# Projection and attention in one program: the QKV products of later batches beside the first iteration's row maxima

## Chip, core and metric

One core of a Trainium2 chip runs the whole kernel. The metric is the device time of one execution in microseconds (us). Engines: PE (TensorE), DVE (VectorE), ACT (ScalarE), POOL (GpSimd) and SP (SyncE, which here only issues transfers). Each engine runs its own instructions in program order; semaphores connect them.

## What is computed

Two post-layernorm layers on x of shape (4, 1024, 128). The change touches the first step, causal attention with 16 heads of 8 columns and a linear position term:

```python
qkv = x @ W_qkv.T                                   # x: (4, 1024, 128)
q, k, v = jnp.split(qkv, 3, axis=-1)                # 16 heads of 8
scores = jnp.einsum('bhqd,bhkd->bhqk', q, k) * scale - slopes * rel
weights = jax.nn.softmax(jnp.where(causal_mask, min, scores), axis=-1)
out = jnp.einsum('bhqk,bhkd->bhqd', weights, v)     # then W_o, residual, layernorm
```

After it come a ternary-weight FFN, a gated scan, and a mixture of eight experts with one chosen per token, each with residual and layernorm.

## The kernel before

**Projection** (`project`, a block of its own). The tokens are cut into eight tiles of 512, two per batch. Per tile PE makes three products in fp32: queries and keys with the columns of W_qkv in the partitions (L338), and values with the tokens in the partitions (four pieces of 128, L342). Scores are later made in bf16, so queries and keys are each split into three bf16 parts that add up to fp32: ACT copies the product twice, as fp32 (L360) and as the high part (L361); DVE subtracts (L378) and casts the rest to the mid part (L380); POOL subtracts once more for the low part (L325). ACT also copies the values (L364). SP stores the parts of a batch to HBM (L300, `qk_parts`), 128 partitions by 3 parts by 1024 tokens for each of queries and keys, since the heads' rows have to be gathered into other partitions. The parts lie in a buffer for two batches (`rows.part`, in the memory of `probs`), so batch 2 waits in ACT until batch 0 is stored, and batch 3 until batch 1.

**Rows of an iteration** (`ScoreRows.load`). Attention runs over 16 iterations; iteration i takes batch i // 4 and the four heads of group i % 4. The parts lie by pairs of heads, so that a group's rows are 32 of the 128 partitions. Loading an iteration is fourteen transfers: for each of two halves of the partitions, three runs of parts for queries and for keys (L256; 96, 64 and 32 KB) and the key rows with the position term (L259). Buffers for four iterations exist; one-rows (L241), `mask` and `eye` are constants.

**Attention** (`attend`, a second block, which starts when every engine has left the first). For each iteration the row maxima come first: 36 chunks (`CHUNK_LIST`) of score products in a ring of three banks `ps_ring`; PE writes a chunk (L590 for the mask, L594), DVE reduces it (L722). DVE joins the maxima (L730), PE turns them (L602), DVE makes two bf16 rows of the shift (L738, L740), and SP writes them into the query rows of the iteration (L518, eight transfers of 2 KB). Then come 12 steps of scores (PE L609), exp (ACT L708), masks (POOL L572) and value products (PE L626). Within an iteration the maxima of the next two are spread over the steps. Ahead of iteration 0 stand all its own 36 maxima and the first 24 of iteration 1 (`ring.early`), with no step beside them. SP issues the constants of buffers 1 to 3, the loads of iterations 1 and 2, then iteration 0's shift rows.

Of the kernel before, what the change touches and what calls it, by code (L numbers as in the profile page):

```python
# [1 line left out]

# [6 lines left out]
F32 = mybir.dt.float32  # L9
# [7 lines left out]
P = 128  # L17
# [10 lines left out]
QUAD = 4  # L28
# [167 lines left out]
class ScoreRows:  # L196
# [3 lines left out]
    def __init__(self, nc, ctx, n):  # L200
# [10 lines left out]
        self.parts_out, self.OUTS = [sem("parts_out0"), sem("parts_out1")], 2 * 16  # L211
        self.const_in, self.CONST_IN = [sem("const_in0"), sem("const_in1")], (4 * 16, 2 * (AHEAD - 1) * 16)
        self.heads_in, self.HEADS_IN = [sem(f"heads_in{u}") for u in range(AHEAD)], 2 * (2 * len(RUNS) + 1) * 16

    def wait_parts(self, eng):

        for stored in self.parts_out:
            eng.wait_ge(stored, 16 + BATCH // 2 * self.OUTS)
# [16 lines left out]
    def load_constants(self, sp, buffers):  # L235
        if 0 in buffers:
            sp.dma_start(self.mask[:, :, :], self.n.ins["mask"]).then_inc(self.const_in[0], 16)
            sp.dma_start(self.eye[:, :], self.n.ins["eye"]).then_inc(self.const_in[min(buffers)], 16)
        for u in buffers:
            for a in range(2):  # L240
                sp.dma_start(self.queries[u][self.of(a, PART_ROWS, MAX_ROWS), :, :],  # L241
                             self.n.ins["one_rows"]).then_inc(self.const_in[min(buffers)], 16)

    def load(self, sp, i, u):

        b, g = i // QUAD, i % QUAD
        for a in range(2):
            first = 0
            for k, count in RUNS:
                to = self.of(a, first * HDIM, (first + count) * HDIM)  # L250
                for which, rows, parts in ((0, self.queries, slice(0, count)), (1, self.keys, slice(k, k + 1))):
                    src = self.n.parts[which, parts].rearrange("s b (g a d r) t -> a b g s d (r t)", g=QUAD, a=2, r=2)
                    src = src[a, bass.ds(b, 1), bass.ds(g, 1)].rearrange("b g s d t -> (b g s) d t")
                    if which == 1:
# [3 lines left out]
            src = self.n.ins["key_rows"].rearrange("(g r a) n t -> g a n r t", g=QUAD, a=2)[bass.ds(g, 1), a]  # L258
            sp.dma_start(self.keys[u][self.of(a, PART_ROWS, ROWS), :, :],  # L259
                         src.rearrange("g n r t -> (g n) r t")).then_inc(self.heads_in[u], 16)  # L260


def project(nc, n, rows):


    with ExitStack() as ctx:
# [3 lines left out]
        xt = [rows.spare(which, AHEAD - 1) for which in range(2)]  # L270
        wqkv = sb("wqkv", [P, 3, P], F32)

        full, rest = ([rows.spare(c, u).rearrange("p (w n) -> p w n", w=2) for c in range(CHUNKS)] for u in (1, 2))
        part = rows.part
        ps = ctx.enter_context(nc.psum_tensor("ps_qkv", [P, CHUNKS, 3, GROUP], F32))
        w_in, ones_set = sem("qkv_w_in"), sem("ones_set")
        x_in = [sem("x_in0"), sem("x_in1")]
        projected, copied, rested, split = sem("projected"), sem("copied"), sem("rested"), sem("split")
        parts_out, OUTS = rows.parts_out, rows.OUTS

        FREE = 2
        block = ctx.enter_context(nc.Block())

        def groups(body):

            for i in range(BATCH // 2):
                for u in range(2):
                    for c in range(CHUNKS):
                        body(CHUNKS * (2 * i + u) + c, i, u, c)

        @block.sync
        def _(sp):
            def load(b):
                sp.wait_ge(projected, 3 * CHUNKS * b + 3)
                sp.dma_start(xt[b % 2][:, :], n.ins["x_t"][:, b * SEQ:(b + 1) * SEQ]).then_inc(x_in[b % 2], 16)

            def store(b):
                sp.wait_ge(split, 2 * (FREE + CHUNKS * b) + 2 * CHUNKS)
                for which in range(2):
                    sp.dma_start(n.parts[which, :, b, :, :].rearrange("s p t -> p s t"),  # L300
                                 part[:, b % 2, which, :, :]).then_inc(parts_out[b % 2], 16)

            load(0)
            sp.dma_start(wqkv[:, :, :], n.ins["wqkv"]).then_inc(w_in, 16)
            load(1)
            rows.load_constants(sp, (0,))
            for b in range(2):
                load(b + 2)
                store(b)
            sp.wait_ge(parts_out[0], 16 + OUTS)  # L310
            rows.load(sp, 0, 0)
            for b in range(2, BATCH):
                store(b)

        @block.gpsimd
        def _(pool):
            ones = n.values[:, :, :].rearrange("p t (h c) -> p t h c", h=HEADS)[:, :, :, HDIM:VCOLS]
            pool.memset(ones, 1.0).then_inc(ones_set, 1)
            pool.sem_inc(split, 2 * FREE)

            def body(t, i, u, c):
                for which in range(2):
                    _, mid, low = (part[:, u, which, p, c * GROUP:(c + 1) * GROUP] for p in range(PARTS))
                    pool.wait_ge(rested, 4 * t + 2 * which + 2)
                    pool.tensor_tensor(low, rest[c][:, which, :], mid, ALU.subtract).then_inc(split, 1)  # L325
            groups(body)

        @block.tensor
        def _(pe):
            pe.sem_inc(projected, 3 * CHUNKS * FREE - 3 * CHUNKS + 3)  # L330
            pe.wait_ge(w_in, 16)

            def body(t, i, u, c):
                if c == 0:
                    pe.wait_ge(x_in[u], 16 * i + 16)
# [1511 lines left out]
```

## Time and profile before

| | us |
|---|---|
| median of three runs (1010.78 to 1015.98) | 1014.79 |
| the profiled execution | 1010.79 |
| its span, first to last instruction | 1009.1 |
| PE busy in it | 900.7 |
| DVE busy | 779.3 |
| ACT busy | 576.8 |
| POOL busy | 306.4 |

Attention starts inside the second of the page's forty slices of 25 us. In a timeline row the first number is the start in us, the second how long the row lasts, and the bracket says how long the engine had been idle and what released it. Busy times are shares of the whole span; for a change at the start of the program the stretches at the start have to be read.

### The profile page before, as it was taken

To read this page: it belongs to the slowest core of one execution; us is meant where nothing else is said; L and a number is where in the kernel's file an instruction comes from. 1 tells how busy PE (TensorE), PEld (TensorE's weight loads), DVE (VectorE), ACT (ScalarE), POOL (GpSimd) and SP (SyncE) were. 2 spreads that over 40 slices of the span, in tenths; PEclk is the share of its full clock that TensorE was granted. 3 is DMA by queue.
4 is the path that set the end of the run, shared out by engine and by line. 5 is a ranking of instruction groups with operands and counts; after the bars stand their busy time and mean duration, and the time that the engine had idled before them with its cause. 6 is when DMAs were issued, how large, how long until landed. Compare 5 with 4: busy or idle time off the path is not lost. (4 is left out here: it accounts for less than half of the span.)

```text
span 1009.1 us, 20171 instructions
## 1 busy us (share of the span) xinstructions
PE 900.7 (89%) x6753; PEld 548.3 (54%) x6753; DVE 779.3 (77%) x2045; ACT 576.8 (57%) x896; POOL 306.4 (30%) x445
## 2 busy tenths in 40 slices
PE   7489999999999999999759799999999988599992
PEld 4223333333333333332137588888887866499992
DVE  5798999999999999998643877877778657357775
ACT  4304777777777777777735564555554632266660
POOL 6501222222222222223313333243343330403334
PEclk9656999999999999999959999999999999899996
DMA  4610101111010101123020400000200000322210
GB/s 158 223 70 34 35 33 32 34 33 32 30 32 33 32 29 33 34 69 110 1 64 11 178 11 22 11 22 32 95 22 10 13 22 1 101 70 73 78 49 30
DMA packets 31718, 50.48 MB, mean 50 GB/s; under 512 B 7608, under 2 KB 21304, under 8 KB 31232
## 3 DMA queue, kind: packets, MB, share of 16 engines
q1 hardware_dynamic: 28768, 42.38, 12.9%
q0 software_dynamic: 2848, 6.79, 2.0%
q8 instruction: 59, 0.97, 0.4%
q14 instruction: 43, 0.35, 0.1%
HBM read 33.69 MB, written 15.19 MB: 48 GB/s over the span
## 5 line engine op out<-in xcount | busy, mean ns | idle before, releaser
L708 ACT ACTIVATE probs<-ps_score 128x1024 f32<-128x1024 f32 (+3 forms) x384 | 292.0, 813 | 159.7 <-PE ps_score L609 157.1
L722 DVE TENSOR_REDUCE block_max<-ps_ring 128x1 f32<-128x512 f32 (+2 forms) x576 | 359.6, 683 | 26.8 <-PE ps_ring L594 22.2
L609 PE MATMUL ps_score<-q_rows,k_rows 53*128 53x512 bf16 (+3 forms) x768 | 200.1, 333 | 19.0 <-ACT probs L708 9.3
L572 POOL TENSOR_SCALAR_AFFINE_SELECT probs<-probs 128x256 f32<-128x256 f32 x256 | 105.6, 416 | 342.4 <-ACT probs L708 338.6
L594 PE MATMUL ps_ring<-k_rows,q_rows 51*128 51x128 bf16 (+2 forms) x1280 | 186.7, 277 | 0.4
L626 PE MATMUL ps_out<-probs,v_quad 128*16 128x512 f32 (+3 forms) x1536 | 163.2, 497 | 0.7 <-POOL probs L572 0.5
L609 PEld LDWEIGHTS ps_score<-q_rows,k_rows 53*128 53x128 bf16 x768 | 58.8, 94 | 129.8 <-DVE block_max L722 57.4
L1170 PE MATMUL ps_pair<-x_t,upper_parts 128*128 128x512 f32 x288 | 94.7, 416 | 5.4 <-DVE x_t L1414 4.9
L594 PEld LDWEIGHTS ps_ring<-k_rows,q_rows 51*128 51x128 bf16 x1280 | 74.1, 97 | 23.4 <-DVE block_max L722 12.8
L1615 PE MATMUL expert_ps_z<-expert_x_t,expert_gate_w 128*128 128x128 f32 x624 | 82.2, 280 | 0.4 <-ACT expert_x_t L1657 0.4
L1615 PEld LDWEIGHTS expert_ps_z<-expert_x_t,expert_gate_w 128*128 128x128 f32 x624 | 77.8, 196 | 0.7 <-ACT expert_x_t L1657 0.7
L1135 POOL TENSOR_TENSOR hid_b<-unsplit,hid_b 128x512 fp32r<-128x512 f32 x32 | 42.1, 1316 | 106.5 <-ACT hid_b L1307 106.5
L1170 PE MATMUL ps_hid<-hid_a,upper_parts 128*128 128x512 f32 x256 | 66.3, 407 | 3.6 <-ACT hid_a L1286 2.3
L1132 POOL TENSOR_TENSOR hid_a<-last_slots,hid_a 128x512 fp32r<-128x512 f32 x32 | 40.7, 1283 | 90.0 <-ACT hid_a L1286 90.0
L1170 PEld LDWEIGHTS ps_pair<-x_t,upper_parts 128*128 128x128 f32 x288 | 55.1, 194 | 19.5 <-issue 7.2
L590 PE MATMUL ps_ring<-mask 128*128 128x512 bf16 x128 | 53.2, 416 | 12.1 <-DMA k_rows<-in_key_rows 10.1
L1170 PE MATMUL ps_hid<-hid_b,upper_parts 128*128 128x512 f32 x256 | 61.5, 396 | 0.6 <-POOL hid_b L1135 0.4
L1582 POOL DMA_INDIRECT out<-expert_normal,expert_out_ids x36 | 34.4, 957 | 85.5 <-DVE expert_normal L184 73.9
L1170 PEld LDWEIGHTS ps_hid<-hid_a,upper_parts 128*128 128x128 f32 x256 | 47.6, 188 | 19.2 <-issue 4.0
L1705 DVE TENSOR_TENSOR expert_hid_t<-expert_ps_z,expert_gelu 128x512 f32<-128x512 f32 x39 | 27.0, 692 | 39.9 <-PE expert_ps_z L1615 38.7
L626 PEld LDWEIGHTS ps_out<-probs,v_quad 128*16 128x16 f32 x1536 | 25.4, 94 | 57.0 <-issue 56.1
L590 PEld LDWEIGHTS ps_ring<-mask 128*128 128x128 bf16 x128 | 12.4, 97 | 79.5 <-DVE block_max L722 43.9
(180 smaller groups left out, 1334.6 us busy)
## 6 DMA issues: line engine op xcount, KB each, us to landing
qk_parts<-probs SPq DMA_DIRECT2D x8, 768.0 KB, 5.6
sb_e<-in_e SPq DMA_DIRECT2D x2, 2048.0 KB, 10.4
expert_rows<-slots SPq DMA_DIRECT2D x31, 129.0 KB, 2.1
q_rows<-qk_parts SPq DMA_DIRECT2D x32, 96.0 KB
k_rows<-qk_parts SPq DMA_DIRECT2D x32, 96.0 KB
q_rows<-qk_parts SPq DMA_DIRECT2D x32, 64.0 KB
k_rows<-qk_parts SPq DMA_DIRECT2D x32, 64.0 KB
q_rows<-shift SPq DMA_DIRECT2D x128, 2.0 KB
```

Source lines behind the costliest of these rows:

```text
L572: pool.affine_select(out=tile, in_=tile, compare_op=ALU.is_ge, fill=0.0, base=0, pattern=[[0, 2], [1, P]], channel_multiplier=-1).then_inc ...
L590: pe.matmul(ps_ring[:, bank, :].rearrange("p (o k) -> p o k", o=len(blocks)), mask[:, 0, :], later, start=True, stop=False)
L594: last = pe.matmul(ps_ring[:, bank, m * width:(m + 1) * width], rows.query(u, j, MAX_ROWS, slice(qb * P, (qb + 1) * P)), rows.key(u, j, MA ...
L609: made = pe.matmul(ps_score[:, j, span(s):GROUP], rows.key(u, j, ROWS, slice(kb * P, (kb + 1) * P)), rows.query(u, j, ROWS, slice(c * GROU ...
L626: last = pe.matmul(ps_out[32 * j:32 * j + VCOLS, span(s):GROUP], v_quad[u % 2][:, kb, j * VCOLS:(j + 1) * VCOLS], probs[:, s % (LAG + 1), ...
L708: act.activation(probs[:, s % (LAG + 1), 2 * pair:2 * pair + 2, span(s):GROUP], ps_score[:, 2 * pair:2 * pair + 2, span(s):GROUP], ACT.Exp ...
L722: dve.tensor_reduce(out, ps_ring[:, bank, :].rearrange("p (m k) -> p m k", k=width), axis=AX.X, op=ALU.max).then_inc(ring_free, 1)
L1132: pool.tensor_tensor(hid_a[:, 1, m, :], gated[:, m % 2, :], hid_a[:, 0, m, :].bitcast(F32), ALU.subtract).then_inc(gated_split, 1)
L1135: pool.tensor_tensor(hid_b[:, 1, m, :], unsplit[:, m % 2, :], hid_b[:, 0, m, :].bitcast(F32), ALU.subtract).then_inc(hid_split, 1)
L1170: last = pe.matmul(out, (upper, lower)[weight][k][at], x[part], start=start and i == 0, stop=stop and i == len(parts) - 1)
L1582: pool.indirect_dma_start(n.out[:, :], bass.IndirectOffsetOnAxis(to[:, k:k + 1], 0), rows_out[:, k, :], None).then_inc(scattered, 16)
L1615: last = pe.matmul(ps_z[:, u % 2, side, k * P:(k + 1) * P], gate_w[:, u % 2, side, k * P:(k + 1) * P], x_t[:, u % 2, :], start=True, stop= ...
```

## The change

Projection and attention become one block. `project` becomes a class `Project` whose steps are issued from inside `attend`'s engine programs; its products use the banks of `ps_score` and `ps_out`, which attention needs only later.

- Tiles 0 to 3 (`SPLIT`): ACT makes the high part and both mid parts and copies the values; DVE subtracts from the PSUM bank directly, and makes the key's low part; POOL makes the query's low part. Tiles 4 to 7: ACT copies the full product as well (seven copies), and POOL makes all four subtractions. The key goes ahead of the query. The query's weights are scaled once on DVE. ACT runs an `Exp` on one column first, which loads its table.
- PE makes the products of tiles 0 to 4 and two of tile 5, then iteration 0's maxima; one of the remaining seven products stands after maxima 8, 12, ... 32.
- SP stores the first 32 partitions of batch 0, then loads half of iteration 0; ACT loads the other half after tile 3. Then SP stores the rest of batch 0 and batch 1, loads iteration 1, and stores batches 2 and 3. After the last parts ACT loads iteration 2. Iteration 0's shift rows are issued half by SP and half by ACT.
- `wait_parts` of SP and ACT now wait for four semaphores, one per batch; PE waits for an iteration's constants with its first maximum; DVE clears `ps_out` in the middle of the early maxima.

```diff
@@ class ScoreRows
-    def load(self, sp, i, u):
+    def load(self, sp, i, u, halves=range(2), stored=None):
         b, g = i // QUAD, i % QUAD
-        for a in range(2):
+        for a in halves:
+            src = self.n.ins["key_rows"].rearrange("(g r a) n t -> g a n r t", g=QUAD, a=2)[bass.ds(g, 1), a]
+            sp.dma_start(self.keys[u][self.of(a, PART_ROWS, ROWS), :, :],
+                         src.rearrange("g n r t -> (g n) r t")).then_inc(self.heads_in[u], 16)
+        if stored is not None:
+            sp.wait_ge(stored, self.OUTS)
+        for a in halves:
             first = 0
...
+class Project:
+    SPLIT = 4
+    TILES = CHUNKS * BATCH
...
+    def bank(self, which, t):
+        return self.ps_score[:, 2 * (t % 2) + which, :]
+    def full(self, which, t):
+        return self.left[which][:, 1, :]
+    def remains(self, which, t):
+        return self.left[which][:, t % 2 if t < self.SPLIT else 0, :]
+    def wait_parts(self, eng, b):
+        for which in range(2):
+            eng.wait_ge(self.low[which], CHUNKS * (b + 1))
+            eng.wait_ge(self.mid[which], CHUNKS * (b + 1))
...
+    def products(self, pe, t):
+        b, c = t // CHUNKS, t % CHUNKS
+        x = self.xt[b % 2][:, c * GROUP:(c + 1) * GROUP]
+        if t == 0:
+            pe.wait_ge(self.w_in, 16)
+        if c == 0:
+            pe.wait_ge(self.x_in[b % 2], 16 * (b // 2 + 1))
+        for which in (1, 0):
+            if t == 0 and which == 0:
+                pe.wait_ge(self.w_scaled, 1)
+            if t >= 2:
+                pe.wait_ge((self.rest if t - 2 < self.SPLIT else self.high)[which], t - 1)
+            pe.matmul(self.bank(which, t), self.wqkv[:, which, :], x, start=True, stop=True).then_inc(self.made[which], 1)
+            yield
+        if t:
+            pe.wait_ge(self.values_taken, t)
+        for k in range(GROUP_TILES):
+            last = pe.matmul(self.ps_out[:, k * P:(k + 1) * P], x[:, k * P:(k + 1) * P], self.wqkv[:, 2, :],
+                             start=True, stop=True)
+        last.then_inc(self.values_made, 1)
+        yield
+
+    def on_act(self, act, tiles):
+        for t in tiles:
...
+            for which in (1, 0):
+                act.wait_ge(self.made[which], t + 1)
+                if t >= self.SPLIT:
+                    act.wait_ge(self.low[which], t)
+                    act.activation(self.full(which, t), self.bank(which, t), ACT.Copy)
+                act.activation(self.part(which, t, 0), self.bank(which, t), ACT.Copy).then_inc(self.high[which], 1)
+
+            def cut(which):
+                act.wait_ge(self.rest[which], t + 1)
+                act.activation(self.part(which, t, 1), self.remains(which, t), ACT.Copy).then_inc(self.mid[which], 1)
+
+            if t < self.SPLIT:
+                cut(1)
+            act.wait_ge(self.values_made, t + 1)
...
+            if t >= self.SPLIT:
+                cut(1)
+            cut(0)
...
+    def on_dve(self, dve):
+        dve.wait_ge(self.w_in, 16)
+        dve.tensor_scalar(self.wqkv[:, 0, :], self.wqkv[:, 0, :], float(HDIM) ** -0.5, None, ALU.mult).then_inc(self.w_scaled, 1)
+        for t in range(self.SPLIT):
+            self.make_rest(dve, t, 1)
+            self.make_rest(dve, t, 0)
+            self.make_low(dve, t, 1)
+
+    def on_pool(self, pool):
+        for t in range(self.SPLIT):
+            self.make_low(pool, t, 0)
+        for t in range(self.SPLIT, self.TILES):
+            self.make_rest(pool, t, 1)
+            self.make_rest(pool, t, 0)
+            self.make_low(pool, t, 1)
+            self.make_low(pool, t, 0)
...
@@ attend, sync
-            rows.load_constants(sp, range(1, AHEAD))
-            for i in range(1, AHEAD - 1):
-                load(i, i)
-            store_shift(0, 0, NCHUNKS)
+            project.load(sp, 0)
+            sp.dma_start(project.wqkv[:, :, :], n.ins["wqkv"]).then_inc(project.w_in, 16)
+            project.load(sp, 1)
+            rows.load_constants(sp, (0,))
+            project.load(sp, 2)
+            project.wait_parts(sp, 0)
+            project.store(sp, 0, slice(0, P // QUAD), project.first_out)
+            rows.load(sp, 0, 0, (0,), project.first_out)
+            project.store(sp, 0, slice(P // QUAD, P), rows.parts_out[0])
+            store_batch(1)
+            project.load(sp, 3)
+            rows.load_constants(sp, (1,))
+            rows.load(sp, 1, 1, stored=rows.parts_out[0])
+            store_batch(2)
+            store_batch(3)
+            project.wait_made(sp, BATCH - 1)
+            rows.load_constants(sp, (AHEAD - 2, AHEAD - 1))
+            store_rows(sp, 0, NCHUNKS, range(QUAD // 2))
             rows.wait_parts(sp)
@@ attend, gpsimd
+            project.on_pool(pool)
+            pool.wait_ge(project.values_taken, CHUNKS * BATCH)
@@ attend, tensor
-            pe.wait_ge(rows.const_in[0], rows.CONST_IN[0])
-            pe.wait_ge(cleared, 1)
+            products = itertools.chain(*(project.products(pe, t) for t in range(project.TILES)))
+            for _ in range(3 * (project.SPLIT + 1) + 2):
+                next(products)
             for r in range(NCHUNKS):
                 find_max(0, 0, r, r, r % RING)
+                if r >= 8 and r % 4 == 0:
+                    next(products, None)
             turn_max(0, NCHUNKS, NCHUNKS % RING)
...
+            for which in range(2):
+                pe.wait_ge(project.high[which], project.TILES)
+            pe.wait_ge(cleared, 1)
@@ attend, scalar
-            act.wait_ge(cleared, 1)
+            act.wait_ge(table_set, 1)
+            act.activation(table_in[:, :], table_in[:, :], ACT.Exp)
+            project.on_act(act, range(project.SPLIT))
+            rows.load(act, 0, 0, (1,), project.first_out)
+            project.on_act(act, range(project.SPLIT, project.TILES))
+            project.wait_parts(act, BATCH - 1)
+            rows.load(act, 2, 2)
+            store_rows(act, 0, NCHUNKS, range(QUAD // 2, QUAD))
@@ attend, vector
-            dve.memset(ps_out[:, :], 0.0).then_inc(cleared, 1)
+            project.on_dve(dve)
...
                 find_max(1, 1, r, NCHUNKS + 1 + r, (NCHUNKS + 1 + r) % RING)
+                if r == ring.early // 2:
+                    dve.wait_ge(project.values_taken, project.TILES)
+                    dve.memset(ps_out[:, :], 0.0).then_inc(cleared, 1)
```

## Rows read from the trace of the kernel before

**Rows 1.** The page: span, and the granted clock in forty slices.

```profile
span 1009.1 us, 20171 instructions
PEclk9656999999999999999959999999999999899996
```

**Rows 2.** Stretches: start:end, length, busy us per engine, granted clock, DMA share, GB/s.

```profile
core 0: us, PE busy (x) PEld busy (x) DVE busy (x) ACT busy (x) POOL busy (x), PEclk, DMA share, GB/s
0.00:44.40 44.40, 24.98 (x96) 15.05 (x97) 28.87 (x33) 21.60 (x41) 28.00 (x24) 0.88 0.54 189
44.40:68.30 23.90, 21.34 (x88) 6.82 (x88) 22.31 (x37) 0.00 (x0) 0.00 (x0) 0.50 0.30 109
68.30:84.50 16.20, 14.90 (x64) 5.00 (x65) 15.12 (x27) 0.00 (x0) 0.00 (x0) 0.50 0.15 51
```

**Rows 3.** Timeline of the projection: table load, batch 0's end, and the first maximum.

```profile
7.38 1.28 ACT L360 ACT_TABLE_LOAD   x1 [7.38 <-PE ps_qkv L338]
...
16.73 1.53 POOL L325 TENSOR_TENSOR probs<-k_rows,probs 128x512 bf16<-128x512 f32 x1 [0.36 <-DVE probs L380]
...
18.29 0.94 SPq L300 DMA_DIRECT2D qk_parts<-probs  x2
...
24.32 1.15 POOL L325 TENSOR_TENSOR probs<-k_rows,probs 128x512 bf16<-128x512 f32 x1 [0.36 <-DVE probs L380]
24.73 0.60 ACT L360 ACTIVATE q_rows<-ps_qkv 128x512 f32<-128x512 f32 x1 [4.80 <-DMA qk_parts<-probs]
...
44.41 0.59 PE L590 MATMUL ps_ring<-mask 128*128 128x512 bf16 x1 [10.14 <-DMA k_rows<-in_key_rows]
```

**Rows 4.** Timeline from the first maximum to the first score, merged.

```profile
43.31 5.38 SPq L241 DMA_DIRECT2D q_rows<-in_one_rows  x6
...
45.65 22.59 DVE L722 TENSOR_REDUCE block_max<-ps_ring 128x4 f32<-128x512 f32 x36 [1.66 <-PE ps_ring L594]
...
69.67 6.67 SPq L518 DMA_DIRECT2D q_rows<-shift  x8
70.01 12.47 DVE L722 TENSOR_REDUCE block_max<-ps_ring 128x4 f32<-128x512 f32 x20 [0.37 <-PE ps_ring L594]
...
84.48 0.60 PE L609 MATMUL ps_score<-q_rows,k_rows 53*128 53x512 bf16 x1
```

**Rows 5.** Groups by form, 0 to 44 us: busy, mean ns, idle before.

```profile
L325 POOL TENSOR_TENSOR probs<-q_rows,probs 128x512 bf16<-128x512 f32 x8 | 12.3, 1533 | 11.2 <-DVE probs L380 11.2
...
L361 ACT ACTIVATE probs<-ps_qkv 128x512 bf16<-128x512 f32 x16 | 9.9, 618 | 0.0
```

**Rows 6.** Transfers: page (median us to landing), and SP's timeline, six loads of iteration 1.

```profile
qk_parts<-probs SPq DMA_DIRECT2D x8, 768.0 KB, 5.6
...
expert_rows<-slots SPq DMA_DIRECT2D x31, 129.0 KB, 2.1
...
48.73 0.73 SPq L256 DMA_DIRECT2D q_rows<-qk_parts  x1
...
52.06 0.35 SPq L256 DMA_DIRECT2D k_rows<-qk_parts  x1
```

**Rows 7.** Timeline: two query and key products (two instructions each) at half and full clock.

```profile
27.43 3.34 PE L338 MATMUL ps_qkv<-k_rows,wqkv 128*128 128x512 f32 x4 [4.06 <-ACT values L364]
...
31.50 1.88 PE L338 MATMUL ps_qkv<-k_rows,wqkv 128*128 128x512 f32 x4
```

**Rows 8.** PE's last row of tile 3 (timeline), and granted clock in half-us stretches.

```profile
22.31 1.05 PE L342 MATMUL ps_qkv<-wqkv,q_rows 128*128 128x128 f32 x8
...
26.50:27.00 0.50, 0.00 (x0) 0.00 (x0) 0.47 (x3) 0.50 (x2) 0.00 (x0) 0.82 1.01 385
...
30.00:30.50 0.50, 0.50 (x2) 0.25 (x1) 0.50 (x1) 0.00 (x0) 0.50 (x1) 0.77 1.01 352
```

**Rows 9.** PE's timeline: score products that begin step 4, then an iteration or its step 4.

```profile
95.32 0.39 PE L609 MATMUL ps_score<-q_rows,k_rows 53*128 53x512 bf16 x1
...
113.04 0.39 PE L609 MATMUL ps_score<-q_rows,k_rows 53*128 53x512 bf16 x1
...
121.32 0.39 PE L609 MATMUL ps_score<-q_rows,k_rows 53*128 53x512 bf16 x1
...
139.31 0.39 PE L609 MATMUL ps_score<-q_rows,k_rows 53*128 53x512 bf16 x1
```

More of the change, by code:

```diff
@@ L278, in project @@
[L278 to L326, printed above, removed]
@@ L371, in _ @@
-        @block.vector
-        def _(dve):
-            def body(t, i, u, c):
-                for which in range(2):
-                    high, mid, _ = (part[:, u, which, p, c * GROUP:(c + 1) * GROUP] for p in range(PARTS))
-                    left = rest[c][:, which, :]
-                    dve.wait_ge(copied, 3 * (FREE + t) + which + 1)
-                    dve.tensor_tensor(left, full[c][:, which, :], high, ALU.subtract).then_inc(rested, 1)
-                    dve.wait_ge(rested, 4 * t + 2 * which + 1)
-                    dve.tensor_copy(mid, left).then_inc(rested, 1)
-            groups(body)
+        self.n, self.rows, self.ps_score, self.ps_out = n, rows, ps_score, ps_out
@@ new lines, in __init__ @@
+        self.xt = [rows.spare(which, AHEAD - 1) for which in range(2)]
+        self.left = [rows.spare(which, AHEAD - 2).rearrange("p (v n) -> p v n", v=2) for which in range(2)]
+        self.wqkv = sb("wqkv", [P, 3, P], F32)
+        self.w_in, self.w_scaled, self.ones_set = (sem(k) for k in ("qkv_w_in", "q_w_scaled", "ones_set"))
+        self.x_in = [sem("x_in0"), sem("x_in1")]
+        self.made, self.high, self.rest, self.mid, self.low = (
+            [sem(f"{k}_made_{w}") for w in "qk"] for k in ("product", "high", "rest", "mid", "low"))
@@ new lines, in make_rest, with make_low @@
+    def make_rest(self, eng, t, which):
+        eng.wait_ge(self.high[which], t + 1)
+        if t < self.SPLIT:
+            if t >= 2:
+                eng.wait_ge(self.low[which], t - 1)
+            full = self.bank(which, t)
+        else:
+            eng.wait_ge(self.low[which], t)
+            full = self.full(which, t)
+        eng.tensor_tensor(self.remains(which, t), full, self.part(which, t, 0), ALU.subtract).then_inc(self.rest[which], 1)
+    def make_low(self, eng, t, which):
+        eng.wait_ge(self.mid[which], t + 1)
+        eng.tensor_tensor(self.part(which, t, 2), self.remains(which, t), self.part(which, t, 1),
+                          ALU.subtract).then_inc(self.low[which], 1)
@@ L498, in attend, with store_rows @@
         raw["win_t"] = [raw_win[:, :]]
+        def store_rows(eng, u, number, heads):
+            eng.wait_ge(ring_free, number + 1)
+            for j in heads:
+                for p in range(2):
+                    r = MAX_ROWS + p
+                    dst = rows.queries[u][rows.of(j % 2, r, r + 1), j // 2, :]
+                    eng.dma_start(dst.rearrange("o (b q) -> o b q", b=SEQ_TILES),
+                                  shift[j * SEQ_TILES:(j + 1) * SEQ_TILES, p, :]).then_inc(shift_in, 16)
         @block.sync
```

109 lines of the change are left out of this document (43 added, 66 removed).

## Prediction

> **What bounds the kernel now.** I read the page first, to find the stretch that the change touches: span and clock line [rows 1] show PE busy nearly everywhere and the granted clock at half (1.2 GHz) in the second slice to the fourth. The diff touches only what stands ahead of attention's iteration 0, so the second view is the table of stretches [rows 2], cut at three events: PE's first maximum at 44.4 us, the end of iteration 0's maxima at 68.3, and PE's first score product at 84.5. From there on every iteration has a fixed order (26.3 us from one first score to the next [rows 9]) that the diff leaves alone. So the question is only by how much 84.48 us, the first score product [rows 4], moves, and whether the steps behind it run at another clock.
>
> The timeline then says who sets 84.48. In the projection [rows 3] POOL finishes batch 0's low parts at 18.26 and SP stores the batch at 18.29; ACT, which waits for that store because two batches share one buffer, gets on at 24.73. The block ends only when all four batches are stored, and PE's first maximum starts at 44.41 after 10.14 us of idleness, though only batch 0's heads are needed for it. From 44.41 to 68.24 DVE is the bound: 36 maxima in 22.59 us without a gap [rows 4], 0.63 us each; then the turn of the maxima (1.7 us) and 24 maxima of iteration 1, of which 20 take 12.47 us. The shift's rows go out on SP from 69.67 to 76.34 and are not late. From first maximum to first score: 84.48 - 44.41 = 40.1 us, of which nearly all is DVE's.
>
> **The change, part by part, in the order of the path.**
>
> (1) Batch 0's parts are ready earlier. ACT's table load of 1.28 us stood behind the first product [rows 3]; now it is issued ahead of any data, on an idle engine, and costs nothing. ACT still makes five copies per tile (0.62 us each [rows 5]), and the key comes first so that its chain starts before the query's product. Followed copy by copy, POOL's last subtraction for batch 0 ends near 15.8 us instead of 18.26. The subtraction takes 1.53 us beside DVE's work and 1.15 alone [rows 3, 5]; between these the end is 15.5 to 15.9. I take 15.8. DVE's new scaling of the query's weights (128 columns) hides behind the key's product.
>
> (2) Only a quarter of batch 0 (32 of 128 partitions, two transfers of 192 KB) is stored before iteration 0's loads. A whole batch took 24.73 - 18.29 = 6.4 us; a 129 KB transfer lands in 2.1 us and a 768 KB one in 5.6 [rows 6]. I take 3.3, nearer the smaller size: 19.1 us.
>
> (3) The loads of iteration 0 are shared: six on SP, and seven with the key rows on ACT. Six such loads on SP go out between 48.73 and 52.41 [rows 6], 0.62 us each. SP is done at 22.8. ACT has tiles 2 and 3 to copy first and starts at about 20; it is done at 24.4. With 2.1 us to land that is 26.5, and SP's stores of the rest of batch 0 and of batch 1 (2.75 MB) are issued from 22.8 on and run beside ACT's last loads. I add 1.0: iteration 0's heads are in at 27.5 us (26 to 31). Nothing else holds PE's first maximum, as PE's products of tiles 0 to 5 end near 23, as they do now [rows 8]. So the first maximum moves from 44.4 to 27.5: 16.9 us gained, the main term.
>
> (4) The 40.1 us stay, as DVE's maxima are the same, plus DVE's clearing of the score output that moves in among the early maxima (0.5 us). New among them: seven of PE's remaining products, one after every fourth maximum from the ninth. PE may be two banks ahead of DVE, 1.26 us, less its own time for a maximum. At half clock that is 21.34 busy us [rows 2] by 36, so 0.59: slack 0.65. A product takes 1.67 us at half clock and 0.94 at full [rows 7]. At half clock each product stops DVE for about 1.0 us, 7 to 8 us in all; at full clock PE needs half of 0.59 for a maximum and the product fits in, 0 us. Which clock holds? PE will have been idle 4 us, and in the trace of before the clock had fallen 3.4 us after the last product of batch 1 (end 23.36, change in the half-us row 26.50 [rows 8]), so I expect the maxima to start at half. Through 40 us of maxima alone, with PE waiting for DVE in each, it never rose. But with the four-pass products it rose 2.8 us after their start at 27.43 [rows 7, 8]. Products that leave PE no gap should raise it after two or three: I take 2.5 us (0 to 8).
>
> (5) The later tiles (4 to 7) put seven copies on ACT and four subtractions on POOL per tile, at 1.15 to 1.53 us each: 4.6 to 6.1 us of POOL per tile, while PE passes a tile's products in 12 maxima (7.6 us). So POOL keeps up, and the last parts are ready some 2 us after the last maximum (27.5 + 1.3 + 22.6 + 2.5 = 53.9): 55.9. Behind that wait on ACT are queued fourteen loads for iteration 2 and half of the shift's rows, and the first score waits for these rows. Fourteen loads at 0.53 are 7.4 us, four rows at 6.67/8 us [rows 4] are 3.3, and 2.1 to land: 68.7. The maxima end PE's other wait at 27.5 + 40.1 + 0.5 + 2.5 = 70.6. So the rows are covered, by only 1.9 us; uncovered they would cost what they are late. SP's own queue (two stores, four constant rows at 5.38/6 = 0.9 us [rows 4], its four shift rows) is done earlier. On DVE, behind the wait for the values, stand twelve early maxima; the last values are copied before the last maximum of iteration 0. POOL's copy of iteration 0's values and its masks now queue behind its last subtraction at 55.9, and PE's scores behind a wait for the last high parts; both are needed only after 70. Cost taken: 0 (0 to 4).
>
> (6) Clock in iteration 0. Its first four steps took 95.32 - 84.48 = 10.8 us at half clock; the same four in iteration 1, at full, 121.32 - 113.04 = 8.3 [rows 9]. If the products have raised the clock and the early maxima hold it, 2.6 us come back. I take it whole (0 to 2.6).
>
> **Sum.** First score at 70.6 instead of 84.48 is 13.9 us, and 2.6 from the clock: 16.5. The profiled execution took 1010.79 us (span 1009.1), so 994.3. The median of the runs shown is 4.0 us above that execution, so by it 998.3; I put the forecast between, at 996.
>
> **Rivals.** *The clock stays at half* through the whole prologue (chance 0.20). For it: 40 us of maxima at 0.50 [rows 2]. Against: the rise within 3 us of products. Then the products cost 7.5, the first score is at 75.6, and nothing comes back: 8.9 gained, 1002 us.
>
> *The second queue saves no issue time* (0.15). All hardware transfers of before are issued by SP, so no row shows two queues at once. If descriptors were made for one queue at a time, the thirteen loads of (3) would go out in 8.1 us and SP's store between them, heads in at 30.2, and after the last parts 18.5 us of issues would stand in one line before the last shift row: 58.6 + 18.5 + 2.1 = 79.2 as first score, 7.9 us gained with the clock, 1003 us. The Trainium skill ("Perfetto Trace Analysis", section "DMA Instruction — HWDGE (DVE, Sync)") says this: the descriptor generator is shared by the sequencers and locked while it makes one transfer's descriptors. No run here shows it yet.
>
> *The heads' priority ends at the queue* (0.08): the 2.75 MB of stores share the transfer engines evenly with ACT's loads, which then land with them, 7 us after 22.8 at the 385 GB/s of [rows 8], near 31: 3 us less gain, 997 to 998.
>
> *Slower:* ACT is a slow issuer (0.05). It has 25 transfers to issue on the path: 7 before the first maximum and 18 before the first score. With d us each the first score stands at 52.6 + 25 d (20 + 7d + 2.1 to the heads, 26.4 to the last maximum, 2 to the last parts, 18 d, 2.1). It equals 87.1, no gain, at d = 1.38; above that the kernel is slower. At d = 2.0 it is 102.6: 15.5 us lost, 1026 us. SP's own, 0.62 with idle transfer engines and 0.9 under load [rows 4, 6], speak against it.
>
> **How the numbers follow.** The forecast's own case has 0.52, ending between 990 (clock full from the first maximum on and heads in at 26.5: 20 us off 1010.8) and 1000. The two rivals at 1002 and 1003 reach 1007 with the offset of the median; together with the third that holds over 8 in 10. About 0.5%, 5 us, is what a measurement of this kernel can tell. All cases but the last lie more than that below 1014.8; with some weight for what I have not seen: faster 0.91, same 0.04, slower 0.05.
>
> **What the profile after would show.** First maximum at 27.5 (step 3; if near 31, the rivals on the queues); DVE's 36 maxima 25 us from first to last (step 4; 30 if the clock stays); the first score product directly behind the last early maximum and not behind a shift row (step 5); granted clock 1.00 at the first score (step 6); iterations from the second on of equal length as before. The prediction is wrong if PE waits for copies of ACT between the maxima, or if the first score comes after 75.

## The result, and the profile after

The forecast of 996 us was wrong, with its sign. The changed kernel takes 1020.75 us (median of six runs, 1014.03 to 1023.67) against 1013.50 for the kernel before (six runs): ratio 1.007, interval 1.0048 to 1.0091, so 0.7% slower. Its profiled execution took 1019.26 us.

The page after, span and granted clock, beside [rows 1]:

```profile
span 1017.5 us, 20169 instructions
PEclk9575999999999999999969999999999998799997
```

The timeline after, rows of several engines in order of time, answers to [rows 3, 4]: start, length, engine, line, operation, count, idle time before and what ended it.

```profile
0.81 1.28 ACT L750 ACT_TABLE_LOAD   x1 [0.81 <-PEq L1908]
15.49 0.81 SPq L319 DMA_DIRECT2D qk_parts<-probs  x2
18.77 0.87 SPq L264 DMA_DIRECT2D q_rows<-qk_parts  x1
22.40 0.52 SPq L264 DMA_DIRECT2D k_rows<-qk_parts  x1
23.28 0.31 ACTq L264 DMA_DIRECT2D k_rows<-qk_parts  x1
34.09 0.58 PE L644 MATMUL ps_ring<-mask 128*128 128x512 bf16 x1 [11.70 <-DMA k_rows<-qk_parts]
42.38 2.48 DVE L789 TENSOR_REDUCE block_max<-ps_ring 128x1 f32<-128x512 f32 x4 [1.45 <-PE ps_ring L648]
54.59 7.02 DVE L789 TENSOR_REDUCE block_max<-ps_ring 128x1 f32<-128x512 f32 x11 [0.39 <-PE ps_ring L648]
67.84 3.20 SPq L531 DMA_DIRECT2D q_rows<-shift  x4
71.21 6.87 DVE L789 TENSOR_REDUCE block_max<-ps_ring 128x2 f32<-128x512 f32 x11
72.16 0.34 ACTq L264 DMA_DIRECT2D k_rows<-qk_parts  x1
72.54 3.03 ACTq L531 DMA_DIRECT2D q_rows<-shift  x4
88.02 0.59 PE L644 MATMUL ps_ring<-mask 128*128 128x512 bf16 x1 [11.22 <-DMA q_rows<-shift]
88.54 0.61 PE L663 MATMUL ps_score<-q_rows,k_rows 53*128 53x512 bf16 x1
```

Two waits for transfers stand out. ("The heads" are the query and key rows of iteration 0, which PE's first maximum needs.) The last load of iteration 0 was issued by 23.6 us (row 23.28), and PE's first maximum started at 34.09: 10.3 us ahead of [rows 3], not 16.9. And DVE was done with the early maxima at 78.08, but the first score product stood at 88.54, 4.06 us later than in [rows 4]: PE waited for shift rows that ACT had issued by 75.57, 12.4 us before.

The stretches after, with the columns of [rows 2]: from the first maximum, the early maxima, the wait, iteration 0's first four steps, and two cuts out of the wait.

```profile
34.00:61.60 27.60, 24.09 (x120) 10.87 (x120) 22.45 (x36) 15.10 (x28) 16.87 (x15) 0.76 0.28 105
61.60:78.10 16.50, 14.29 (x61) 4.60 (x61) 15.83 (x29) 0.00 (x0) 1.80 (x3) 0.58 0.42 150
78.10:88.50 10.40, 0.48 (x1) 0.10 (x1) 0.00 (x0) 0.00 (x0) 0.00 (x0) 0.50 0.16 65
88.50:99.00 10.50, 10.50 (x61) 3.68 (x60) 7.58 (x13) 5.52 (x8) 3.25 (x8) 0.53 0.04 16
82.00:84.00 2.00, 0.00 (x0) 0.00 (x0) 0.00 (x0) 0.00 (x0) 0.00 (x0) 0.50 0.13 53
84.00:86.00 2.00, 0.00 (x0) 0.00 (x0) 0.00 (x0) 0.00 (x0) 0.00 (x0) 0.50 0.13 51
```

The last two rows carry the explanation. Only the loads of iterations 2 and 3 and the rows are on the way then, no engine works, and still the share of the 16 transfer engines is 0.13, as much as two of them, moving 51 to 53 GB/s where [rows 8] show 385. The trace's packets say the same: from 82 to 86 us two are in flight at once for 3.75 us of the four. Nothing else is there to slow these loads, and the small shift rows stand behind them in ACT's queue.

**Where the 25.0 us went** (1019.26 less the 994.3 that the sum gave for the profiled execution). At the first score 88.54 - 70.6 = 17.9: the heads 6.6 us late (34.1 for 27.5), the maxima up to the end of the early ones 0.9 longer (44.0 for 43.1), the wait for shift rows 10.4. Then 2.6 that the clock should have brought, less 1.1 made up in attention: some 19.5 at attention's last copy (504.12 us against 501.14 before). The other 5.4 lie behind attention, in code that the change does not touch.

### The profile page after: what moved, and what is told of

The parts are those of the page before. It is cut to its first block and busy times, and to the rows that moved or that the text cites. A ratio compares the mean times of both kernels' runs of the same rounds, so it can differ in the third digit from the quotient of the medians.

```text
span 1017.5 us, 20169 instructions
## 1 busy us (share of the span) xinstructions
PE 899.7 (88%) x6753; PEld 552.1 (54%) x6753; DVE 758.4 (75%) x2026; ACT 582.2 (57%) x905; POOL 305.9 (30%) x450
## 3 DMA queue, kind: packets, MB, share of 16 engines
q1 hardware_dynamic: 28325, 41.13, 12.4%
## 5 line engine op out<-in xcount | busy, mean ns | idle before, releaser
L648 PE MATMUL ps_ring<-k_rows,q_rows 51*128 51x128 bf16 (+2 forms) x1280 | 182.7, 273 | 1.1 <-DVE block_max L789 0.4
L1240 PE MATMUL ps_pair<-x_t,upper_parts 128*128 128x512 f32 x288 | 98.6, 431 | 5.2 <-DVE x_t L1484 4.9
L1240 PEld LDWEIGHTS ps_pair<-x_t,upper_parts 128*128 128x128 f32 x288 | 57.8, 203 | 19.8 <-issue 6.7
## 6 DMA issues: line engine op xcount, KB each, us to landing
sb_e<-in_e SPq DMA_DIRECT2D x2, 2048.0 KB, 10.5
```

Source lines behind the costliest of these rows:

```text
L648: last = pe.matmul(ps_ring[:, bank, m * width:(m + 1) * width], rows.query(u, j, MAX_ROWS, slice(qb * P, (qb + 1) * P)), rows.key(u, j, MA ...
L1240: last = pe.matmul(out, (upper, lower)[weight][k][at], x[part], start=start and i == 0, stop=stop and i == len(parts) - 1)
```

## The experiments

The theory after the comparison: **few engines.** A load of two or three parts occupies only two or three transfer engines, so iteration 0's loads land late and iteration 2's loads hold up the shift rows queued behind them. Rivals: ACT's queue or the shift rows are slow in themselves; the stores of batches 0 and 1 take the bandwidth from the heads; and, for the maxima, the length of the products. Ratios are to the kernel before, run in the same session; experiments with one run have none.

The marks of all profiles, in us. The last two columns show where a span comes from: attention proper (first score to the start of ACT's last copy of `ps_out`) and everything behind that copy.

| kernel | first maximum | first score | last copy | first score to last copy | last copy to the span's end |
|---|---|---|---|---|---|
| before | 44.41 | 84.48 | 501.14 | 416.7 | 508.0 |
| before_again | 44.92 | 85.00 | 501.49 | 416.5 | 511.0 |
| before_spread | 43.87 | 83.94 | 500.09 | 416.2 | 514.6 |
| changed | 34.09 | 88.54 | 504.12 | 415.6 | 513.4 |
| after_again | 34.17 | 90.34 | 505.55 | 415.2 | 507.5 |
| rows_first | 34.89 | 81.93 | 500.96 | 419.0 | 514.8 |
| rows_first_again | 35.62 | 82.45 | 502.52 | 420.1 | 507.6 |
| rows_on_sp | 33.89 | 83.07 | 499.32 | 416.3 | 513.5 |
| hold_stores | 33.15 | 93.67 | 510.24 | 416.6 | 513.3 |
| spread | 29.79 | 87.45 | 504.34 | 416.9 | 508.6 |
| spread_hold | 27.11 | 88.90 | 505.77 | 416.9 | 510.3 |
| spread_rows_first | 30.04 | 78.78 | 495.56 | 416.8 | 512.8 |
| spread_rows_first_warm | 29.70 | 84.71 | 498.86 | 414.2 | 512.6 |
| halved_products | 29.30 | 80.76 | 497.60 | 416.8 | 513.4 |

**1. The shift rows ahead of iteration 2's loads.**

```diff
-            rows.load(act, 2, 2)
             store_rows(act, 0, NCHUNKS, range(QUAD // 2, QUAD))
+            rows.load(act, 2, 2)
```

> ACT issues its half of iteration 0's shift rows ahead of iteration 2's loads instead of behind them; nothing else differs from the changed kernel, where the last shift row is issued at 75.6 us and the first score waits for it until 88.0. Theory A (the rows stand behind iteration 2's loads in ACT's queue, and those loads move on only a few of the sixteen transfer engines, so 0.8 MB take about 14 us): the first score comes directly behind the last early maximum, near 78.7 us, 9.8 us earlier; iteration 2's loads then land near 90 to 94 and may hold its first maximum at step 4 (about 89) for up to 5 us. Time 5 to 10 us below the changed kernel. Theory B (a shift row simply needs 12 us from issue to use): issued near 66, used from 78, the same. So this run tells whether the place in the queue decides at all; if the first score stays at 88, both are wrong and the wait is for SP's half.

Ratio 1.0036 (1.0006 to 1.0067). The rows' wait is gone, as expected, with the first score at 81.93 and not the 78.7 foreseen; the time did not follow. Timeline, the shift rows, the last early maxima, the first score and one row behind it:

```profile
66.81 4.32 ACTq L531 DMA_DIRECT2D q_rows<-shift  x4
71.84 3.58 SPq L531 DMA_DIRECT2D q_rows<-shift  x4
75.57 7.73 DVE L789 TENSOR_REDUCE block_max<-ps_ring 128x2 f32<-128x512 f32 x12
81.93 0.61 PE L663 MATMUL ps_score<-q_rows,k_rows 53*128 53x512 bf16 x1
93.03 0.39 PE L644 MATMUL ps_ring<-mask 128*128 128x512 bf16 x1 [1.73 <-DMA k_rows<-qk_parts]
```

The last row names the next to be late: the first maximum of iteration 2, at 93 us, waits for the loads that were moved behind the rows. In the table this kernel alone needs 419 to 420 us from first score to last copy, at least 2 more than any other, so attention ends where it did before. Reordering two slow things in one queue moves the wait; it does not remove it.

**2. All shift rows on SP**, `range(QUAD // 2)` there made `range(QUAD)` and ACT's call dropped.

> All eight shift rows of iteration 0 go out on SP, as before the change; ACT still loads iteration 2 at the same time. SP issues them from about 67.8 to 74.3 us. Theory A (only what stands ahead in the same queue counts, at half speed where the other queue uses the same transfer engines): landed by 76 to 79, first score 78.7 to 80. Theory B (12 us per row whatever the queue): first score at 86 to 87.

A single run: 1014.62 us.

```profile
72.27 6.00 SPq L531 DMA_DIRECT2D q_rows<-shift  x8
83.07 0.60 PE L663 MATMUL ps_score<-q_rows,k_rows 53*128 53x512 bf16 x1
```

Eight rows issued up to 78.27 were in by the time the early maxima ended, 82.98. That is 4.7 us behind the last issue: a row does not need 12 us by itself; what is ahead of it in its queue does that. Iteration 2's loads stay where they were in ACT's queue, and its first maximum, at 92.18 us, waits for no transfer. So in this one profile attention's last copy stands at 499.32 us, 1.8 ahead of the kernel before: the other queue takes away both waits without a faster load.

**3. One part per transfer.** The loads of two and three parts are cut so that each transfer has one part (8 partitions); the count of the semaphore follows.

```diff
-                to = self.of(a, first * HDIM, (first + count) * HDIM)
-                for which, rows, parts in ((0, self.queries, slice(0, count)), (1, self.keys, slice(k, k + 1))):
+                for s in range(count):
+                    to = self.of(a, (first + s) * HDIM, (first + s + 1) * HDIM)
+                    for which, rows, p in ((0, self.queries, s), (1, self.keys, k)):
```

> Order and queues as in the changed kernel; each load of two or three parts of a head group is cut into transfers of one part (8 partitions), 24 and two key rows per iteration instead of 12 and two. Theory A (a load of 24 partitions whose source has 3 parts outermost moves on 3 transfer engines, one of 2 parts on 2): an iteration's rows now land some 2 to 4 us after their last issue instead of 10; iteration 0's heads are in near 27 to 29 us instead of 34.0, and the shift rows 2 to 3 us after their issue, so the first score is near 73 to 76 instead of 88.5 and the time 12 to 15 us lower than the changed kernel's. Theory B: twice as many issues, rows 12 us after a later issue: first score at or above 85. A third, that the stores of 2.75 MB and not the loads' own shape hold iteration 0's heads: these stay near 34.

Ratio 0.9997 (0.9962 to 1.0033). Two stretches with these loads on the way, then the 36 maxima, and the first maximum:

```profile
78.00:80.00 2.00, 1.87 (x10) 0.57 (x8) 1.94 (x4) 0.00 (x0) 0.00 (x0) 0.50 0.50 152
82.00:84.00 2.00, 0.00 (x0) 0.00 (x0) 0.00 (x0) 0.00 (x0) 0.00 (x0) 0.50 0.53 112
31.00:64.80 33.80, 30.99 (x114) 13.21 (x111) 22.66 (x37) 14.52 (x28) 17.17 (x16) 0.50 0.35 117
29.79 0.59 PE L643 MATMUL ps_ring<-mask 128*128 128x512 bf16 x1 [6.87 <-DMA k_rows<-qk_parts]
```

The engines' share is 0.50 to 0.53, eight of them, at two to three times the rate, and the heads are in 4.3 us earlier. But the first score came at 87.45, not at 73 to 76: the clock stayed at half through all 36 maxima (33.8 us), and ACT's longer list of issues still ended with the shift rows, at 82.06. PE waited 6.29 us for those rows. This half of the expectation failed.

**4. SP holds the rest of batch 0's store until the heads are in**, without and with the cut loads (`sp.wait_ge(rows.heads_in[0], rows.HEADS_IN)` ahead of the second store).

> SP stores the rest of batch 0 only when iteration 0's rows are in. If the stores of 2.75 MB beside them hold the heads (the priority ends at the queue), iteration 0's first maximum comes at 26 to 28 us instead of 34.1. If the loads' own transfers take some 14 us (theory A), it comes at 31 to 33. ACT's tile 4 waits for the store of batch 0 and gets on 8 to 10 us later than in the changed kernel (35.6 us), so the later products and the whole time are later, by 3 to 8 us.

> One-part transfers, and SP stores the rest of batch 0 only when iteration 0's rows are in: with neither cause of their lateness. The first maximum came at 34.1 us in the changed kernel, 33.2 with the stores held, 29.8 with one-part transfers. If the shape of the loads is the main cause and the stores are the rest, it now comes at 25.5 to 27; if something else holds it (ACT's place in its program, the landing of the first quarter), it stays at 29 to 30. The time is no better, since tile 4 waits for the store that is held.

A single run each: 1025.29 and 1017.85 us. First maximum: 34.1 unedited, 33.2 with the hold, 29.8 with the cut, 27.1 with both.

```profile
33.15 0.59 PE L645 MATMUL ps_ring<-mask 128*128 128x512 bf16 x1 [11.21 <-DMA k_rows<-qk_parts]
39.33 0.60 ACT L354 ACTIVATE k_rows<-ps_score 128x512 f32<-128x512 f32 x1 [19.81 <-DMA qk_parts<-probs]
```

```profile
22.88 0.32 ACTq L263 DMA_DIRECT2D k_rows<-qk_parts  x1
27.11 0.59 PE L644 MATMUL ps_ring<-mask 128*128 128x512 bf16 x1 [5.17 <-DMA k_rows<-qk_parts]
```

The shape of the loads makes 4.3 to 6.0 us, the stores 0.9 to 2.7. The 0.9 is no clear effect: kernels whose program is the same up to there have their first maximum anywhere from 33.89 to 35.62 us in the table. The 2.7 goes beyond the scatter of the cut kernels (29.3 to 30.0), in one profile. Even with both, 3.9 us pass from the end of the last issue to the use, not 2.1. The hold itself is no gain: it delays batch 0's store, on which ACT's tile 4 waits because two batches share a buffer; that copy starts at 39.33 us after 19.81 of idleness instead of at 35.62, 3.7 later and not the 8 to 10 expected.

**5. Both remedies: one part per transfer, and the rows first.**

> Both mends together: one-part transfers, and ACT's shift rows ahead of iteration 2's loads. Theory A (two steps of the prediction failed: the rows of iteration 0 land late, and the shift rows stand behind iteration 2's loads): first maximum near 30 us as with one-part transfers alone, no wait of PE for a shift row, and the first score directly behind the last early maximum: at 74 us if the clock rises among the products as it did in the changed kernel (48 us), at 82 if it stays at half as it did with one-part transfers alone. Time 5 to 13 us below the changed kernel, 0.5 to 1% below before. Rival C (the shift rows are not what counts, since iteration 2's rows then come late and hold step 4 by the same time): PE waits 5 us or more for k_rows or q_rows at step 4 and the time is that of the kernel with one-part transfers alone, ratio to before 1.00.

1007.18 us, ratio 0.9922 (0.9896 to 0.9948): faster than both kernels.

```profile
63.66 4.24 ACTq L530 DMA_DIRECT2D q_rows<-shift  x4
67.98 4.57 SPq L530 DMA_DIRECT2D q_rows<-shift  x4
72.42 8.92 DVE L788 TENSOR_REDUCE block_max<-ps_ring 128x2 f32<-128x512 f32 x14
78.78 0.60 PE L662 MATMUL ps_score<-q_rows,k_rows 53*128 53x512 bf16 x1
```

The first score stands directly behind the early maxima, 5.7 us ahead of [rows 4], and 5.6 us are still there at the last copy. Neither of these two remedies alone gave this; experiment 2's queue gave 1.8 us of it without either.

**6. The cut loads in the kernel before**, to see whom the gain belongs to.

> The kernel before, with one-part transfers alone. There the rows of iteration 0 wait for the end of the projection's block anyway, and no shift row was late, so theory A expects no change: first maximum 43 to 45 us, first score 84 to 85, ratio 0.997 to 1.003. If the one-part transfers are worth 5 us by themselves, wherever they stand, the ratio is 0.995 or less, and the gain of the mended kernel is not the change's.

Ratio 0.9986 (0.9966 to 1.0006), first score 83.94, 0.5 to 1.1 us earlier than in the two profiles of before. By this profile at most about 1 of the 5.7 us of experiment 5 is the cut's own; the rest belongs to the merged program once its transfers land.

**7. Keep the clock up.** To experiment 5 are added six unread products ahead of the maxima, and an unread product after every fourth early maximum.

> As the one before, and PE gets products that nobody reads: six while it waits for iteration 0's rows and one after every fourth of the early maxima of iteration 1; PE's wait for the last high parts moves ahead of the early maxima. Theory D (the half clock makes each of the seven real products stop DVE for 1.45 us, where it is 0.3 at full, and costs 2.6 us in iteration 0's first four steps): clock 1.00 from the first maximum to the first score, 36 maxima in 24 to 25 us from first to last instead of 26 to 34, first score at 70 to 73 us, first four steps in 8.3 us instead of 10.8; time 3 to 10 us below the kernel without them. If the clock is not the cause of DVE's stops, the maxima take as long as without, and the added products (0.94 to 1.67 us each) make it slower.

Ratio 0.9974 (0.9954 to 0.9994), slower than experiment 5 by 5 us. Windows around the two points at which the clock fell, and two rows of DVE among the early maxima:

```profile
29.00:30.00 1.00, 0.30 (x1) 0.10 (x1) 0.00 (x0) 0.00 (x0) 0.00 (x0) 1.00 1.05 371
31.00:32.00 1.00, 0.75 (x6) 0.43 (x6) 1.00 (x3) 1.00 (x3) 0.05 (x1) 0.86 1.07 408
33.00:34.00 1.00, 1.00 (x6) 0.44 (x5) 1.00 (x2) 0.85 (x2) 1.00 (x2) 0.50 1.01 299
...
58.00:59.00 1.00, 0.00 (x0) 0.00 (x0) 1.00 (x3) 0.74 (x2) 0.70 (x1) 1.00 0.00 0
59.00:60.00 1.00, 0.31 (x1) 0.12 (x2) 0.60 (x2) 0.00 (x0) 1.00 (x2) 0.51 0.00 0
63.71 2.48 DVE L795 TENSOR_REDUCE block_max<-ps_ring 128x1 f32<-128x512 f32 x4 [1.85 <-PE ps_ring L647]
67.64 2.48 DVE L795 TENSOR_REDUCE block_max<-ps_ring 128x4 f32<-128x512 f32 x4 [1.44 <-PE ps_ring L647]
```

The added products did not hold the clock. They ended at 28.3, before the heads were in, PE was idle 1.40 us and again 0.63, and the half clock followed; it rose later and fell once more after the idle stretch at 58. So gaps were shortened, not closed, and whether a chain without any would keep the clock was not tried. What is shown is the price: at half clock an added product stopped DVE for 1.4 to 1.9 us. And what a full clock is worth behind them: from 84.7 to 95.0 us it was granted 1.00, and first score to last copy took 414.2 us, 2.6 less than experiment 5's.

**8. The products in halves**, one of 256 columns after every second maximum instead of one of 512 after every fourth, on experiment 5.

> On the kernel with one-part transfers and the shift rows first: each product is made in two halves of 256 columns, and a half stands after every second of iteration 0's maxima from the ninth, fourteen halves instead of seven whole products. Theory D (a product stops DVE because it is longer than what PE may run ahead of DVE, so at half clock 1.45 us each and 0.3 at full): a half at half clock (0.84 us) stops DVE for 0 to 0.4 us; 36 maxima take 24 to 28 us from first to last in place of 30.9, and the first score comes near 73 to 76 in place of 78.8. Time 2 to 5 us below the kernel with whole products. If PE's total work decides and not the length of a piece, the maxima take the same 30 to 31 us, and the time is the same.

Ratio 0.9940 (0.9915 to 0.9964), not told apart from experiment 5's.

```profile
30.50:64.10 33.60, 32.24 (x122) 15.26 (x119) 23.28 (x36) 14.63 (x28) 15.91 (x15) 0.50 0.36 122
```

Smaller pieces make smaller and more stops: 33.6 us at half clock against experiment 3's 33.8. So it is not a product's length, it is PE's total: 36 maxima of 0.59 and seven products of 1.67 are 32.9 us.

**9. Second profiles** of the kernel before, the changed one and experiment 1, unedited.

> The kernel before once more, unedited, for a second profile. In question is the stretch from the first score product to the end of the span, whose work the change does not touch: 1009.1 - 84.48 = 924.6 us in the first profile of before, 929.0 in that of the changed kernel, 930.8 in that of before with its loads cut. Theory R (this stretch scatters from one execution to the next, with the places of the half-clock stretches in the token layers): here it lies anywhere from 924 to 932, and the granted clock between 800 and 900 us differs from the first profile's 0.93. Rival M (the merged program lengthens it by some 4 us): 924 to 926 here.

> The changed kernel once more, unedited. First score: 88 to 89 again, with the shift rows last (both theories). From there to the end, theory R: anywhere from 924 to 932. Rival M: 928 to 930 again.

> The kernel with the shift rows ahead of iteration 2's loads once more, unedited: its first profile had the longest stretch behind the first score product, 933.9 us, though its first score stood 2.6 us earlier than that of before. First score 80 to 83 again. Theory R: 924 to 934, not tied to the first look. Rival M: 933 to 935, since the edit would be what lengthens it.

The first scores repeat within 2 us. From there to the span's end it took 927.5, 922.7 and 927.7 us: the rival's three ranges all missed, and theory R's held but for 922.7, which lies below its 924. Behind the last copy the changed kernel had 513.4 us and then 507.5, the kernel before 508.0 and 511.0, experiment 1 514.8 and 507.6. Windows from 860 to 880 and 880 to 900 us of the changed kernel's first profile, then of its second:

```profile
860.00:880.00 20.00, 15.31 (x80) 12.80 (x79) 11.98 (x51) 2.39 (x4) 7.83 (x8) 0.84 0.22 74
880.00:900.00 20.00, 12.82 (x93) 12.18 (x94) 3.37 (x8) 9.20 (x20) 3.83 (x4) 0.74 0.30 77
```

```profile
860.00:880.00 20.00, 10.98 (x73) 9.26 (x71) 10.97 (x47) 3.35 (x6) 8.88 (x10) 0.94 0.28 94
880.00:900.00 20.00, 17.70 (x133) 17.38 (x134) 4.86 (x13) 10.57 (x25) 2.77 (x3) 0.81 0.31 74
```

The same program takes up to 7 us more or less there, with the granted clock at 0.84 and 0.74 in one execution and 0.94 and 0.81 in the other. So a single profile's 5.4 us behind attention are no effect that can be read from it.

## Why the prediction was wrong, point by point

**The chain was read rightly; its transfers were not.** Steps 1 and 2 held: batch 0 is stored from 15.49 us (15.8 foreseen), the table load at 0.81 costs nothing, the first loads go out at 18.77 (19.1).

**Step 3 failed by its last term, "2.1 us to land".** Issue was nearly as priced: SP's six loads went out from 18.77 to 22.92, ACT's seven from 18.95 to 23.59. The 2.1 was [rows 6]'s figure for a 129 KB transfer of another kind, used for several loads in flight at once. From the end of the last issue to the use it was 10.5 us, for 2.1 and the 1.0 added for SP's stores; experiments 3 and 4 take 4.3 to 6.0 of it away with the shape of the loads and 0.9 to 2.7 with the stores beside them. The number was to be had from the trace of before: while loads of the same shape were in flight there, its stretch 70 to 72 us reads

```profile
70.00:72.00 2.00, 1.64 (x11) 0.63 (x10) 1.94 (x4) 0.00 (x0) 0.00 (x0) 0.50 0.14 53
```

two engines' worth again, 53 GB/s. The 768 KB of an iteration at that rate are some 15 us, an estimate; from the first issue to the use it was 34.09 - 18.77 = 15.3. The Trainium skill ("DMA: Bandwidth & Descriptors", section "Why a DMA increments its semaphore by 16 and not by 1") has the rule: a hardware transfer runs on the largest number of engines, up to 16, that divides the slowest dimension longer than one of both access patterns, and on the lowest-numbered ones. Loads whose first dimension is two or three parts would so use two or three, and one-part loads of 8 partitions eight; the shares of 0.13 and of 0.50 to 0.53 agree.

**Step 5 failed by the same 2.1**, here for the last shift rows behind fourteen loads: 12.4 us. The step saw that the rows were "covered, by only 1.9 us" and queued behind iteration 2's loads, and then priced only the issues. These took 9.6 us for the fourteen loads (62.88 to 72.50) where it had 7.4, which alone would have cost nothing: 75.57 + 2.1 = 77.7 is still ahead of 78.08. Experiments 1 and 2 show the place, the shares of 0.13 the reason; with the cut loads (experiment 3) the last rows were in use 4.9 us after their issue (86.93 - 82.06) instead of 12.4. Experiment 1 adds what the step did not ask: those loads have a due time of their own, near 91 to 93 us, so in one queue both orders leave something late, unless the loads become faster or the rows take SP's queue.

**Step 4 was wrong on the clock and mis-sized for the half clock.** "Products that leave PE no gap should raise it after two or three": in the changed kernel it rose only at about 47, and in the maxima of experiments 3 and 8 not at all. At half clock the step gave 1.0 us a product; DVE's rows show 1.45. The slack of 0.65 was counted as if it were there for every product. DVE takes 0.63 us a maximum and PE 0.59, so after one stop the lead grows by 0.04 a maximum, some 0.16 by the next product: 1.67 - 0.16 is 1.5. Beside products, at half clock, PE is the bound of this stage. As the clock rose midway, the changed kernel paid 26.3 us for its 36 maxima, near the 25.1 foreseen, which was luck and hid the error; experiment 3 shows its full size, 33.8 where the step's own half clock gives 30.

**Step 6 failed** by its condition that the early maxima hold the clock. After the rise it fell again at about 64 us, behind an idle stretch of PE at the turn of the maxima, and was still at half at the first score:

```profile
61.98 0.28 PE L656 MATMUL ps_ring<-eye,row_max 128*32 128x128 f32 x1 [1.86 <-DVE row_max L797]
64.00:66.00 2.00, 1.99 (x11) 0.69 (x12) 2.00 (x5) 0.00 (x0) 0.00 (x0) 0.56 1.01 380
```

With 0.53 granted in iteration 0's first four steps, these took 10.5 us (88.54 to 99.04) for the 8.3 foreseen. The price itself was right, as experiment 7 shows.

**The rivals.** The second queue does save issue time: the two sets of issues of step 3 ran side by side, thirteen in the 4.8 us from 18.77 to 23.59 where the rival had 8.1, and SP's six took 4.15 us beside ACT's against 3.68 alone [rows 6]. The Trainium skill ("Perfetto Trace Analysis", section "DMA Instruction — HWDGE (DVE, Sync)") describes the descriptor generator as locked for exclusive use by one transfer; the trace does not agree with a lock as long as a whole issue, and a shorter one it does not exclude. ACT is no slow issuer either; the rival on the slower side had the right place, ACT's list between the last parts and the shift rows, and the wrong mechanism. The stores' rival, at 3 us, is borne out by 2.7 in one profile with the cut loads and by no clear effect without. The clock's rival foresaw the clock of experiment 3's maxima and priced it too low, at the same 1.0 us a product.

**What stays open.** At attention's last copy the changed kernel is 3.0 us (first profiles) and 4.1 us (second) behind the kernel before, less than the 4.9 to 9.2 that the interval allows, and experiment 1's median is above before's although its attention ends alike. Whether the stretch behind attention is longer on average in these kernels, by some 3 us, or only scatters, two profiles of each do not decide. Nor was it found what makes the clock rise in one execution's maxima and not in another's.

## What to carry to other kernels

Price a load to its landing, by the share of the transfer engines and the rate that the trace shows for that same kind of load in flight; "issued" is not "landed", and the shape of an access pattern can leave it on two engines of sixteen. A small urgent transfer goes into another queue or ahead of the bulk in its own; in the second case ask when that bulk is due as well. Work slipped into a stage whose bound is another engine is free only for the lead that is rebuilt between two pieces, at the clock that the stage really has.

## What the runs showed of the hardware

With the cut loads half of the transfer engines were busy and moved 112 to 152 GB/s; with the uncut ones, as much as two, at 51 to 53. Cutting cost little issue time: ACT's 26 issues of experiment 5 took from 67.94 to 79.21 us, the 14 uncut ones of the changed kernel from 62.88 to 72.50. And the clock differed within one chain of maxima: in the changed kernel it was granted 0.51 and then 1.00 (rows below), in experiment 8 0.50 for all 33.6 us, with PE busy 32.24 of them.

```profile
35.30:47.40 12.10, 11.18 (x46) 4.76 (x43) 9.14 (x15) 8.58 (x16) 9.31 (x9) 0.51 0.25 91
47.40:61.60 14.20, 11.70 (x69) 5.31 (x68) 13.31 (x22) 6.52 (x12) 7.56 (x7) 1.00 0.31 116
```
